# Diagonal products, Gram sums and column means regrouped around a serial middle stage, on eight cores

## The edit

- The 24 products of the diagonal with itself and with the opposite diagonal leave TensorE's start (behind the first two octets) and go into the accumulation of `cov` behind the loop: 8 of them ahead of the mean, 16 behind it. ScalarE's copy and VectorE's masking of their separate result go; their operand moves to another buffer.
- In the last octet GpSimd adds the older octet and its tree at tile 2 and not at tile 4. The sum over the last octet itself goes from VectorE to GpSimd, behind the last row sums.
- The mean of the features is accumulated by TensorE, 16 products over `f1`, in place of VectorE's reduction and one product.
- In each layer VectorE forms `prod` as soon as its product is out, ahead of the copy of the mean column.
- There are fewer fillers behind the loop, and 54 in place of 40 at the start.
- Units 2 and 3 are stored strip by strip as unit 1 is. The far unit is loaded behind the other early ones, once the diagonal's products are out.

```diff
@@ -49,10 +49,10 @@
...
-BY_STRIP = 2
+BY_STRIP = 4
 BY_HALF = 2
 EDGE_STEP = 12
-WARM_START = 40
+WARM_START = 54
...
@@ -393,8 +393,7 @@
...
         wt = early_use[0:ROWS, 0:at].rearrange("p (k l o) -> p k l o", l=LAYERS, k=15)
-        dia2s = early_use[:, at:at + dia_blocks * FEATS].rearrange("p (b f) -> p b f", f=FEATS)
-        at += dia_blocks * FEATS
+        dia2s = ring_own[:, FAR_SLOT - 1, 0:dia_blocks * FEATS].rearrange("p (b f) -> p b f", f=FEATS)
@@ -459,7 +457,7 @@
...
         late = slice(late_range * REGIONS, (late_range + late_octets) * REGIONS)
-        dia_acc = ps[0:FEATS, 0, 512 - PAIR:512]
+        cov = ps[0:FEATS, 3, 0:FEATS]
...
@@ -549,13 +547,11 @@
                 sp.wait_ge(summed, 2 * (pair + 1))
                 sp.wait_ge(far_masked, octets)
                 load(u)
-                if u == 0:
-
-                    sp.wait_ge(far_summed, octets)
-                    load(far_unit)
-
+
+            sp.wait_ge(far_summed, octets)
+            sp.wait_ge(dia_multiplied, 1)
+            load(far_unit)
             sp.wait_ge(matrices_in, 1)
-            sp.wait_ge(dia_cov_done, 1)
             sp.wait_ge(from_pe, 1)
             load(spread_unit)
             for u in range(UNIT_SLOTS, units):
@@ -679,18 +675,27 @@
...
-                if k == 4 and r:
+                if k == (4 if r < octets - 1 else 2) and r:
                     add_octet(r - 1)
 
-                if t == tiles - OCTET + 4:
+                if t == tiles - OCTET + 2:
...
-                    nc.gpsimd.drain().then_inc(gram_reduced, 1)
             add_octet(octets - 1)
+
+            got = stage[:, (octets - 1) % 2].rearrange("p (m e) w -> p m e w", e=2)
+            half = gram_all[:, 0:REGIONS // 2, 0:WIDE]
+            link(nc.gpsimd.tensor_tensor(half, got[:, :, 0, 0:WIDE], got[:, :, 1, 1:1 + WIDE], ALU.add))
+            left = REGIONS // 4
+            while left:
+                link(nc.gpsimd.tensor_tensor(gram_all[:, 0:left, 0:WIDE], gram_all[:, 0:left, 0:WIDE],
+                                             gram_all[:, left:2 * left, 0:WIDE], ALU.add))
+                left //= 2
+            nc.gpsimd.tensor_tensor(gram[:, :], gram[:, :], gram_all[:, 0, 0:WIDE], ALU.add).then_inc(gram_total, 1)
 
             pool.wait_ge(to_pe, 1)
             nc.gpsimd.memset(ones, 1.0).then_inc(ones_done, 1)
@@ -752,15 +757,12 @@
...
-                    weight = 1 / (2. * n * n)
+                    weight = -1. / n
...
-                if q == turn_octets:
-                    act.wait_ge(dia_multiplied, 1)
-                    nc.scalar.activation(dia_cov[:, 3 * CH:], dia_acc, ACT.Copy).then_inc(dia_cov_done, 1)
...
@@ -852,11 +854,10 @@
...
-                    nc.vector.tensor_reduce(feat_sum[:, 2 * CH:], dia_in[:, :, :].rearrange("p b c -> p c b"), AX.X, ALU.add)
+                    nc.vector.tensor_reduce(feat_sum[:, :], dia_in[:, :, :].rearrange("p b c -> p c b"), AX.X, ALU.add)
...
 
-                    nc.vector.memset(dia_cov[:, 0:3 * CH], 0.0)
...
@@ -871,61 +872,56 @@
...
-                    nc.vector.memset(m80[:, :, :], 0.0)
-                    link(nc.vector.memset(mean_row[:, :], 0.0))
-                if t == OCTET * (DIA_OCTET + 4):
-                    dve.wait_ge(dia_cov_done, 1)
-                    link(tt(dia_cov[:, :], dia_cov[:, :], c("blocks"), ALU.mult))
-
-            dve.wait_ge(gram_staged, staged_by(octets - 1))
-            dve.wait_ge(gram_reduced, 1)
-            got = stage[:, (octets - 1) % 2].rearrange("p (m e) w -> p m e w", e=2)
-            for e in range(2):
-                link(nc.vector.tensor_reduce(gram_all[:, e], got[:, :, e, e:e + WIDE].rearrange("p m w -> p w m"), AX.X, ALU.add))
-            link(tt(gram_all[:, 0], gram_all[:, 0], gram_all[:, 1], ALU.add))
-            link(tt(gram[:, :], gram[:, :], gram_all[:, 0], ALU.add))
+                    link(nc.vector.memset(m80[:, :, :], 0.0))
+                    nc.vector.memset(mean_row[:, :], 0.0).then_inc(terms_cleared, 1)
+
+            dve.wait_ge(terms_cleared, 1)
+            dve.wait_ge(matrices_in, 1)
+            dve.wait_ge(dia_mean, 1)
+            own_dia = f1[:, :, 2 * CH:3 * CH]
+            tt(own_dia, own_dia, ps[:, 1, 0:CH].unsqueeze(1).to_broadcast([BLK, nb, CH]), ALU.subtract)
+            dve.wait_ge(sum_added, tiles)
+            dve.wait_ge(from_pe, 1)
+            by_row = ps[:, 0, 0:nb * PAIR].rearrange("p (b c) -> p b c", c=PAIR)
+            nc.vector.scalar_tensor_tensor(f1[:, :, 0:CH], col_sum[:, :, CH:], 1.0 / n, by_row[:, :, 0:CH],
+                                           ALU.mult, ALU.add)
+            nc.vector.scalar_tensor_tensor(f1[:, :, CH:2 * CH], col_sum[:, :, 0:CH], 1.0 / n, by_row[:, :, CH:],
+                                           ALU.mult, ALU.add).then_inc(to_pe, 1)
+            dve.wait_ge(from_pe, 2)
+            mean = ps[:, 2, 0:2 * CH]
+            link(tt(f1[:, :, 0:2 * CH], f1[:, :, 0:2 * CH], mean.unsqueeze(1).to_broadcast([BLK, nb, 2 * CH]),
+                    ALU.subtract))
+            tt(f1[:, :, 3 * CH:4 * CH], f1[:, :, 0:CH], f1[:, :, CH:2 * CH], ALU.add)
+            tt(f1[:, :, 4 * CH:], f1[:, :, 0:CH], f1[:, :, CH:2 * CH], ALU.subtract).then_inc(to_pe, 1)
+            nc.vector.tensor_copy(mean_row[:, 0:2 * CH].rearrange("p (r c) -> p r c", r=2),
+                                  mean[0:1, 0:CH].unsqueeze(1).to_broadcast([1, 2, CH]))
+            nc.vector.tensor_copy(mean_row[:, 2 * CH:4 * CH].rearrange("p (r c) -> p r c", r=2),
+                                  ps[0:1, 1, 0:CH].unsqueeze(1).to_broadcast([1, 2, CH]))
+            nc.vector.tensor_copy(m80[:, 0, 3 * CH:4 * CH], mean[0:1, 0:CH])
+            nc.vector.tensor_scalar(m80[:, 1, 3 * CH:4 * CH], mean[0:1, 0:CH], 2.0 * n, None,
+                                    ALU.mult).then_inc(to_pe, 1)
+
+            dve.wait_ge(gram_total, 1)
...
-            dve.wait_ge(matrices_in, 1)
-            dve.wait_ge(sum_added, tiles)
-            dve.wait_ge(from_pe, 1)
-            by_row = ps[:, 0, 0:nb * PAIR].rearrange("p (b c) -> p b c", c=PAIR)
-            nc.vector.scalar_tensor_tensor(f1[:, :, 0:CH], col_sum[:, :, CH:], 1.0 / n, by_row[:, :, 0:CH],
-                                           ALU.mult, ALU.add)
-            link(nc.vector.scalar_tensor_tensor(f1[:, :, CH:2 * CH], col_sum[:, :, 0:CH], 1.0 / n, by_row[:, :, CH:],
-                                                ALU.mult, ALU.add))
-            nc.vector.tensor_reduce(feat_sum[:, 0:2 * CH], f1[:, :, 0:2 * CH].rearrange("p b c -> p c b"), AX.X,
-                                    ALU.add).then_inc(to_pe, 1)
-            dve.wait_ge(to_pe, 1)
-            dve.wait_ge(from_pe, 2)
-            mean = ps[:, 2, 0:3 * CH]
-            link(tt(f1[:, :, 0:3 * CH], f1[:, :, 0:3 * CH], mean.unsqueeze(1).to_broadcast([BLK, nb, 3 * CH]),
-                    ALU.subtract))
-            tt(f1[:, :, 3 * CH:4 * CH], f1[:, :, 0:CH], f1[:, :, CH:2 * CH], ALU.add)
-            tt(f1[:, :, 4 * CH:], f1[:, :, 0:CH], f1[:, :, CH:2 * CH], ALU.subtract).then_inc(to_pe, 1)
-            for k in range(2):
-                nc.vector.tensor_copy(mean_row[:, 2 * k * CH:2 * (k + 1) * CH].rearrange("p (r c) -> p r c", r=2),
-                                      mean[0:1, 2 * k * CH:(2 * k + 1) * CH].unsqueeze(1).to_broadcast([1, 2, CH]))
-            nc.vector.tensor_copy(m80[:, 0, 3 * CH:4 * CH], mean[0:1, 0:CH])
-            nc.vector.tensor_scalar(m80[:, 1, 3 * CH:4 * CH], mean[0:1, 0:CH], 2.0 * n, None,
-                                    ALU.mult).then_inc(to_pe, 1)
+            dve.wait_ge(rs_done, 1)
             dve.wait_ge(from_pe, 3)
+            tt(phi[:, :], cov, c("block_scale"), ALU.mult).then_inc(to_pe, 1)
             nc.vector.tensor_copy(state[:, FEATS:], ps[0:ROWS, 0, 0:1])
-            nc.vector.tensor_copy(m_col[:, :], ps[0:FEATS, 0, 1:2])
-            link(tt(phi[:, :], ps[0:FEATS, 3, 0:FEATS], c("block_scale"), ALU.mult))
-            tt(phi[:, :], phi[:, :], dia_cov[:, :], ALU.add).then_inc(to_pe, 1)
+            nc.vector.tensor_copy(m_col[:, :], ps[0:FEATS, 0, 1:2]).then_inc(mean_copied, 1)
             for layer in range(LAYERS):
                 done = 4 * layer + 3
+                dve.wait_ge(phi_out, layer + 1)
+                dve.wait_ge(to_pe, 4 * layer + 4)
+                tt(prod[:, :], state[:, 0:FEATS], ps[0:ROWS, 1, 0:FEATS], ALU.mult).then_inc(dve_own, 1)
                 dve.wait_ge(from_pe, done + 1)
                 nc.vector.tensor_copy(col[:, 0:1], ps[0:ROWS, 0, 0:1]).then_inc(dve_own, 1)
-                tt(prod[:, :], state[:, 0:FEATS], ps[0:ROWS, 1, 0:FEATS], ALU.mult).then_inc(dve_own, 1)
                 own_count[0] += 2
-                dve.wait_ge(dve_own, own_count[0] - 1)
+                dve.wait_ge(dve_own, own_count[0])
                 tt(col[:, 1:2], col[:, 0:1], col[:, 0:1], ALU.mult)
-                dve.wait_ge(dve_own, own_count[0])
```

(68 more changed lines are left out.)

## The computation

```python
def layer(x, weights, bias):                      # x: (1, 16, 2048, 2048)
    X = _gn(x)                                    # G=8 groups over channels and both axes, eps 1e-5
    Y = sum(_basis_apply(X, weights[i], blocks)   # 15 terms: X itself, its transpose, its diagonal,
            for i, blocks in enumerate(PARTITIONS))   # row and column means, trace, total; all times W_i
    return x + Y + jnp.sum(bias)

def reference(x, ...):
    for k in range(4):                            # x = x + conv_k(groupnorm(x))
        x = layer(x, weights[k], bias[k])
    return x
```

## Baseline

| | us |
|---|---|
| time, median of 3 runs (range) | 1021.44 (1020.01 to 1021.58) |
| the profiled execution's own time | 1020.01 |
| its span on the slowest core, core 5 (all cores 1007.9 to 1018.0) | 1018.0 |

### Its profile

How to read it: one execution, slowest core, us unless ns; L and a number is a source line. 1 busy time by engine, 2 the same in 40 slices (tenths; PEclk the granted TensorE clock), 3 DMA queues, 4 the chain that set the end, 5 groups by cost and what they waited for, 6 DMA issues and landing times. The chain is left out here.

```text
span 1018.0 us, 38027 instructions; the slowest of 8 cores (1007.9 to 1018.0 us)
## 1 busy us (share of the span) xinstructions
PE 765.3 (75%) x17205; PEld 656.4 (64%) x17205; DVE 757.8 (74%) x457; ACT 86.2 (8%) x212; POOL 498.7 (49%) x912
## 2 busy tenths in 40 slices
PE   8888977677677777776777767667767678999990
PEld 6778967667666666666666766666666666544440
DVE  2576998778787788887887878778878775477770
ACT  3420100000000000000000100000000011100000
POOL 3176887874565455545654665465546552000000
PEclk9998788888999999999999999999999999999995
DMA  8997999999999999999999999999999999399999
GB/s 275 326 328 256 304 321 332 332 331 334 331 337 331 333 332 336 331 335 333 332 334 333 335 332 336 333 333 332 335 333 328 335 339 340 138 266 332 370 353 341
DMA packets 42474, 329.55 MB, mean 324 GB/s; under 512 B 4834, under 2 KB 5218, under 8 KB 6082
## 3 DMA queue, kind: packets, MB, share of 16 engines
q1 hardware_dynamic: 39024, 295.00, 85.0%
q10 hardware_dynamic: 3410, 34.07, 9.5%
HBM read 295.35 MB, written 33.70 MB: 323 GB/s over the span
## 5 line engine op out<-in xcount | busy, mean ns | idle before, releaser
L1024 PE MATMUL ps<-early 128*64 128x65 f32 x16384 | 583.3, 230 | 219.3 <-PEq L1017 178.8
L837 DVE TENSOR_REDUCE ring_own<-early 128x64 f32<-128x2048 f32 x256 | 582.1, 2287 | 181.4 <-PEq L1018 175.7
L1024 PEld LDWEIGHTS ps<-early 128*64 128x64 f32 x16384 | 554.4, 143 | 248.8 <-issue 248.5
L673 POOL TENSOR_TENSOR col_sum<-col_sum,ring_own 64x64 f32<-64x64 f32 (+7 forms) x544 | 167.4, 308 | 292.0 <-DVE ring_own L837 260.9
L615 POOL TENSOR_TENSOR ring_own<-early,const 32x1024 f32<-32x1024 f32 x64 | 185.4, 2915 | 21.7 <-PEq L1018 9.0
L736 ACT ACTIVATE stage<-ps 128x260 f32<-128x260 f32 x120 | 46.5, 388 | 712.7 <-PE ps L1024 701.3
L846 DVE TENSOR_REDUCE far_sum<-ring_own 32x64 f32<-32x2048 f32 x32 | 72.9, 2277 | 1.4 <-POOL ring_own L615 0.6
L602 POOL TENSOR_TENSOR shared<-shared,stage 128x512 f32<-128x512 f32 x62 | 72.5, 1191 | 0.0
L1232 PE MATMUL ps<-ring_own,mixer 128*128 128x512 f32 x96 | 41.6, 593 | 0.4 <-DVE ring_own L976 0.4
L976 DVE SCALAR_TENSOR_TENSOR ring_own<-ps,row_sum,stage 128x1024 f32<-128x1024 f32 x24 | 29.7, 1280 | 12.7 <-PE ps L1232 12.7
L1232 PE MATMUL ps<-early,mixer 128*128 128x512 f32 x80 | 35.0, 594 | 0.0
(11 more groups left out here) (165 smaller groups left out, 187.3 us busy)
## 6 DMA issues: line engine op xcount, KB each, us to landing
early<-band SPq DMA_DIRECT2D x256, 1032.0 KB, 22.1
strips_out<-ring_own ACTq DMA_DIRECT2D x9, 2048.0 KB, 26.2
ring_own<-strips_in SPq DMA_DIRECT2D x6, 2048.0 KB, 21.3
early<-strips_in SPq DMA_DIRECT2D x5, 2048.0 KB, 24.7
strips_out<-early ACTq DMA_DIRECT2D x4, 2048.0 KB, 28.8
strips_out<-ring_own ACTq DMA_DIRECT2D x4, 1024.0 KB, 17.0
strips_out<-early ACTq DMA_DIRECT2D x4, 512.0 KB, 4.3
const<-const_f SPq DMA_DIRECT2D x1, 838.5 KB, 8.0
```

The lines of the kernel that those rows point to most:

```text
L673: last = nc.gpsimd.tensor_tensor(to, to, part_sum[lo:hi, t % sums, h:end], ALU.add)
L837: nc.vector.tensor_reduce(part_sum[:, t % sums].rearrange("p h c -> p c h"), rows_of(s, e), AX.XYZ, ALU.add).then_inc(summed, 1)
L1024: last = mm(regions(q)[lane:lane + WIDE, m // BANK_REGIONS, m % BANK_REGIONS], chunk(s // 2, s % 2, k, False), chunk(s // 2, s % 2, k, Tru ...
```

## A guess before measuring

The prediction took loads at about 333 GB/s to bound the band-tile loop, with waste at the start and in the serial stage. Its terms, -3.5 - 2 + 1.4 - 1.2 - 0.5 = -5.8 us, gave 1015.6 us, range 1011.0 to 1019.5.

## Measured

Run time went up by 0.66%.

The change made the kernel slower: 1028.71 us (1026.93 to 1031.98) against 1021.58 us (1018.71 to 1029.7), each the median of 17 runs. The ratio is 1.0066, with a 95% interval of 1.005 to 1.0081. I had forecast 1015.6 us, faster.

The account below looks back on a forecast made before the run.

Parts of the forecast that it names:

- From the last row sum to the first layer: Serial stage behind the loop: mean by TensorE and diagonal passes cost time, only partly replacing fillers; about +1.4 us.
- My price of 3.5 us for the mean: Mean by TensorE behind the loop: 32 passes with 128-column weights, 3.5 us, against a 1 us reduction, two passes, some fillers.
- the worst case: Start's gain absorbed by GpSimd's masking, TensorE chain at lower clock costs 4 us, late loads collide: about 1024 us; slower 0.06.
- Fewer fillers: Layers: fewer fillers at 0.205 us each save about 0.9 us behind the last layer and 0.3 us inside the layers.
- The start: Loop start: without the diagonal's products and wait, the next octet begins 4 to 5 us earlier; counted as -3.5 us.
- GpSimd behind the last tiles: Behind the last tile: GpSimd's additions and tree, two tiles sooner, fall into idle time; VectorE's last sum becomes limit; -2 us.
- Stores of units 2 and 3 by strip: Mixing of the strips: storing by strip fills little, since loads fill the same stretch; -0.5 us.

## Afterwards

### Why the prediction was wrong

The kernel took 1028.7 us against 1021.6 before; the prediction said 1015.6. The main cause is TensorE's clock, which the change let fall to its lower level, 1.2 of 2.4 GHz, twice in the serial middle stage on all eight cores: about 12 us behind the loop and about 10 us from the later layers into the first strips. With fillers put back or added in both places and every product of the change kept, the clock stayed full and the kernel took 1.0003 times the time of before (0.9978 to 1.0029) instead of 1.0066 (1.005 to 1.0081). That comparison was made on another chip, on which the changed kernel without these fillers was not run. The clock is why the kernel became slower and not the whole of the miss: at the full clock the forecast gain of 5.8 us was not there either.

**From the last row sum to the first layer (forecast +1.4 us): +7.8 us.** This is the step that failed. The change put the mean's and the diagonal's products between the loop and the covariance, where 2 fillers stand in place of 29, and the forecast priced every pass at the full clock. The work was sized about right. With 14 fillers put between the products the clock stayed full and the stretch took 13.0 us on every core; without their 14 x 0.16 us that is an estimated 10.7 us, 1.3 more than before's 9.4. The remaining 6.5 us are the lower clock: the diagonal's 32 passes behind the mean took 4.27 us in place of 2.1 (32 x 0.066), the mean's 5.04 in place of 2.9 (32 x 0.09), the unchanged covariance 3.33 in place of 2.29. My price of 3.5 us for the mean was too high, and the clock more than made up for it. I did hold the lower clock possible, but only as the worst case and as 2.6 us more on this stretch.

**Fewer fillers (forecast -1.2 us): +0.8 us to the first strip, then +2.6 us in the first eight banks.** I took a filler for 0.2 us of TensorE's time that could be saved. The price came from 14 fillers on core 5 before, over which the clock was low for a part; on core 2, at the full clock, 14 of them took 2.28 us, 0.16 us each:

```profile
846.12 2.28 PE ps L1107 x14
```

And they stood largely in waits: between the first layer and the first strip TensorE stood still for 1.3 us before and for 2.3 us with fewer of them. With the counts of before put back, the second low stretch vanished on all cores, the layers took 21.9 us (22.1 before, 22.8 after) and the first eight banks 7.2 us again (9.9 after). From 880 to 890 us no load and no store is under way in the kernel after (0 GB/s on core 4), so nothing hides this loss.

**The start (forecast -3.5 us): about -1.0 us at the end of the tile sums.** VectorE does get the next octet's first tile 4.7 us sooner, but GpSimd's masking of that tile stands right there as before (5.8 us), and VectorE waits again behind the second tile. The loads gain 2.5 us between 80 and 100 us and give 1.1 us back between 100 and 120 us. No run isolated this part, and one profile each does not settle its size: four other kernels with the same start ended their tile sums at 838.6 to 840.2 us, against 838.6 after and 839.5 before.

**GpSimd behind the last tiles (forecast -2 us): -1.4 us,** from 3.7 to 2.3 us between the end of the tile sums and the last row sum. Right in kind, smaller in size.

**Stores of units 2 and 3 by strip (forecast -0.5 us): none seen.** With the layers' fillers put back, so that the clock is full there, the changed kernel needs 138.5 us from the first strip to the end, against 138.4 before; the cores spread over 137.4 to 141.4 us, so that 0.5 us could not be told.

**What started the fall.** Not one group of products. With the mean by VectorE's sum the low stretch behind the loop was half as long (6.0 us) but there on every core; with 23 of the 24 diagonal products left out it was 11.1 us. What these kernels share, up to the fall, is a run of thin passes, 80 or 128 weight columns against 32 moved ones, with no filler of 384 columns among them and at most the two that stand behind them; the runs do not part the thinness of the passes from the lack of fillers. TensorE counts as busy all that while in the changed kernel, 5.00 of 5.00 us in the profile, at a granted clock of 0.50. In the second low stretch it is less clear: there the fewer fillers also left TensorE standing still for longer, 0.63 us in place of 0.31 at the end of three of the four layers. The Trainium skill, page "TensorE: Matmul & The Clock Gate", section "What's actually happening", says that the reduced clock is the default state and that activity releases it. The effect of the added fillers agrees; the profile's busy time does not, since 5.00 of 5.00 us stood beside a clock of 0.50. Its section "HAM oscillation — how this bites in real kernels" tells of a matmul kernel with few rows whose clock swings because of waits for data. Behind the loop the clock fell here without such a wait.

### What to carry to other kernels

In a serial stage of small products, read the granted clock per microsecond on every core beside the chain, and price each product at both levels; a price read from a row counts only with the clock of that row. Fillers of many moved columns are part of the schedule: where real but thin work replaces them, or where they are cut to save their own time, the clock can fall and make TensorE's work behind it up to twice as long (two banks of mixing took 3.71 us in place of 1.91). Adding 14 fillers to a chain with no slack made the stretch 4.2 us shorter. A sum of about 1 us on VectorE beat 32 thin passes of TensorE by an estimated 2.3 us on the chain even at the full clock.

### What the runs showed of the hardware that was not expected

- TensorE without a gap (5.00 busy of 5.00 us) ran at the lower clock for 10 to 17 us on all eight cores while its passes moved 32 to 80 columns each, but for two fillers. The same passes with a filler of 384 columns between every four or eight of the mean's and the diagonal's ran at the full clock.
- Slower cores of a kernel cannot be told by the mean clock of the span: it was 0.960 to 0.969 after and 0.947 to 0.980 before, yet the 20 us or so that mattered were all in the middle stage.
- A filler of 384 bf16 columns cost 0.16 us at the full clock, in a row (14 in 2.28 us) as well as between thin float32 passes. The same 14 took 2.87 us on the core before whose clock was at 0.50 for a part of them.
